# Reordering three pieces of a broadcast load at the front of a cross-attention and FFN kernel

### Which function is being tuned?

```python
def dequantize(imatrix, scales, zeros, group_size, out_dtype):
    rs = jnp.repeat(scales, group_size, axis=0)
    rz = jnp.repeat(zeros, group_size, axis=0)
    return ((imatrix.astype(rs.dtype) - rz.astype(rs.dtype)) * rs).astype(out_dtype)

# x, ctx: (32, 64, 512);  gate, up: (512, 1792);  down: (1792, 512)
x = x + cross_attention(layernorm(x), ctx, Wq, bq, Wk, bk, Wv, bv, Wo, bo)   # 8 heads
h = layernorm(x)
gate = silu(h @ dequantize(gate_w, gate_s, gate_z))
up = h @ dequantize(up_w, up_s, up_z)
x = x + (gate * up) @ dequantize(down_w, down_s, down_z)
```

### What does the change do?

SyncE's list asks for the zeros of pieces 6 and 7 at another place. Before, they were asked for as soon as the zeros of piece 3 had landed, ahead of a wait for the weights of piece 1, after which those of pieces 4 and 5 followed. After it, piece 4 is asked for behind the weights of piece 1, and pieces 5, 6 and 7 behind the weights of piece 3. The wait for the zeros of piece 3 is gone. All that stands behind in the list, `load_down(0)` first, keeps its order.

```diff
             load_zeros(3)
             sync.wait_ge(s_zgu[1], 16)
             load_zeros(2)
-            sync.wait_ge(s_zgu[3], 16)
+            sync.wait_ge(s_wgu[1], 16)
+            load_zeros(4)
+            sync.wait_ge(s_wgu[3], 16)
+            load_zeros(5)
             load_zeros(6)
             load_zeros(7)
-            sync.wait_ge(s_wgu[1], 16)
-            load_zeros(4)
-            load_zeros(5)
             load_down(0)
             load_x(6)
             load_ctx(5)
```

### Where does the old version spend its time?

How to read it: one execution, slowest core, us unless ns; L and a number is a source line. 1 busy time by engine, 2 the same in 40 slices (tenths; PEclk the granted TensorE clock), 3 DMA queues, 4 the chain that set the end, 5 groups by cost and what they waited for, 6 DMA issues and landing times.

```text
span 411.8 us, 10204 instructions
## 1 busy us (share of the span) xinstructions
PE 394.7 (96%) x3901; PEld 310.7 (75%) x3901; DVE 334.1 (81%) x587; ACT 323.3 (79%) x534; POOL 263.4 (64%) x283
## 2 busy tenths in 40 slices
PE   7788899999999999999999999999999999999994
PEld 4666677877777778777788778777788788888872
DVE  4687549889899978899898878898996768777686
ACT  2656898779678888868689788787899899999960
POOL 5763698668975866387658656575766666665550
PEclk9999999999999999999999999999999999999999
DMA  7699999976861010432312010332201002320003
GB/s 224 234 187 267 340 269 260 266 187 147 210 209 27 2 25 27 125 124 94 100 53 78 0 27 11 104 121 86 68 30 51 0 2 76 127 78 26 0 2 102
DMA packets 40250, 44.97 MB, mean 109 GB/s; under 512 B 3810, under 2 KB 29578, under 8 KB 40202
## 3 DMA queue, kind: packets, MB, share of 16 engines
q1 hardware_dynamic: 32242, 36.87, 27.3%
q0 software_dynamic: 7456, 7.34, 11.5%
q10 hardware_dynamic: 504, 0.11, 0.1%
HBM read 35.34 MB, written 8.97 MB: 108 GB/s over the span
## 4 chain that ended last, share of the span: by engine, by line
PE 72%; DVE 9%; DMA 7%; POOL 6%; issue 5%; SPq 0%; POOLq 0%; ACT 0%; DVEq 0%
PE banks L907 22%; PE banks L909 20%; PE banks L920 10%; PE banks L921 10%; DMA wgu<-in_L_ffn_up_w 3%; DVE yT L1178 3%; PE banks L794 3%; DMA yT<-in_L_ffn_down_z 3%; PE banks L851 2%; POOL hr L512 1%; PE banks L811 1%; PE banks L840 1%; POOL t_sb L499 1%; PE banks L821 1%; PE banks L829 1%
## 5 line engine op out<-in xcount | busy, mean ns | idle before, releaser
L681 ACT ACTIVATE banks<-banks,ratio 128x512 f32<-128x512 f32 x336 | 206.9, 660 | 36.2 <-PE banks L909 26.3
L1178 DVE SCALAR_TENSOR_TENSOR yT<-banks,sd,yT 128x512 f32<-128x512 f32 x208 | 153.1, 744 | 34.3 <-PE banks L921 33.9
L907 PE MATMUL banks<-xT,wgu 128*128 128x512 f32 x448 | 180.2, 402 | 0.7 <-DVE t_sb L1163 0.4
L909 PE MATMUL banks<-xT,wgu 128*128 128x512 f32 x448 | 174.9, 390 | 0.0
L499 POOL TENSOR_TENSOR t_sb<-t_sb,u_sb 128x512 f32<-128x512 f32 x56 | 74.3, 1327 | 64.8 <-DVE t_sb L1163 64.5
L907 PEld LDWEIGHTS banks<-xT,wgu 128*128 128x128 f32 x448 | 84.0, 188 | 22.5 <-issue 1.6
L909 PEld LDWEIGHTS banks<-xT,wgu 128*128 128x128 f32 x448 | 84.2, 188 | 15.9
L920 PE MATMUL banks<-hr,wd 128*128 128x512 f32 x224 | 88.2, 394 | 1.8 <-POOL hr L512 1.6
L921 PE MATMUL banks<-hr,wd 128*128 128x512 f32 x224 | 87.3, 390 | 0.0
L512 POOL TENSOR_TENSOR hr<-t_sb,hr 128x512 fp32r<-128x512 f32 x56 | 73.6, 1314 | 5.1 <-ACT hr L703 0.7
L920 PEld LDWEIGHTS banks<-hr,wd 128*128 128x128 f32 x224 | 42.0, 188 | 13.2 <-DVE yT L1178 3.0
(11 more groups left out here) (114 smaller groups left out, 377.7 us busy)
## 6 DMA issues: line engine op xcount, KB each, us to landing
wgu<-z_out SPq DMA_DIRECT2D x14, 512.0 KB, 10.0
swap_d<-xn SPq DMA_DIRECT2D x18, 256.0 KB, 2.0
x_sb<-swap_d SPq DMA_DIRECT2D x72, 64.0 KB, 2.0
x_sb<-in_x SPq DMA_DIRECT2D x16, 256.0 KB, 5.0
out<-x_sb SPq DMA_DIRECT2D x16, 256.0 KB, 2.3
wgu<-in_L_ffn_gate_w POOLq DMA_DIRECT2D x7, 512.0 KB, 12.2
wgu<-in_L_ffn_up_w POOLq DMA_DIRECT2D x7, 512.0 KB, 9.8
wd_in<-in_L_ffn_down_w SPq DMA_DIRECT2D x7, 512.0 KB, 8.7
```

The source lines that it names most:

```text
L681: act.activation(banks[:, bank, :], banks[:, bank, :], ACT.Copy, scale=ratio[:, m, g, it:it + 1]).then_inc(done[n % 2], 1)
L907: pe.matmul(banks[:, bank, :], w, xT[:, c % 2, 0, g, :], start=g == 0, stop=False, skip_group_check=True)
L909: pe.matmul(banks[:, bank, :], w, xT[:, c % 2, 1, g, :], start=False, stop=True, skip_group_check=True).then_inc(full[n % 2], 1)
L1178: dve.scalar_tensor_tensor(y, bank, sd[:, it, b:b + 1], y, ALU.mult, ALU.add).then_inc(s_free, 1)
```

### How fast was the old version?

| what | value |
|---|---|
| time, median of 3 runs | 414.74 us (412.52 to 415.07) |
| profiled execution, its span | 411.8 us |
| PE busy | 394.7 us (96%) |
| DVE, ACT, POOL busy | 334.1, 323.3, 263.4 us |
| granted TensorE clock | 1.000 |
| first FFN matmul | 40.70 us |
| zeros of pieces 6 and 7 issued | from 22.33 us, median 13.0 us to landing |
| weights of piece 1 (`s_wgu[1]`) | issued 20.85 us, 13.0 us to landing |
| weights of piece 3 (`s_wgu[3]`) | issued 28.07 us, 9.8 us to landing |
| weights of piece 2 | issued 28.89 us, 13.3 us to landing |
| zeros of piece 4 | issued 33.84 us, 8.5 us to landing |
| weights of pieces 4 and 5 | issued 42.61 and 44.04 us |

### Did it help?

Change in run time: +0.93%.

| what | before | after |
|---|---|---|
| time, median of 17 runs | 414.74 us | 419.04 us (415.67 to 425.44) |
| ratio | 1 | 1.0093, 95% interval 1.0068 to 1.0118 |
| profiled execution, span | 411.8 us | 414.4 us |
| mean granted TensorE clock | 1.000 | 0.991 |

The change makes the kernel about 0.9% slower, some 3.9 us (414.74 × 0.0093). The ratio leaves out four of the 17 executions of the changed kernel (423.08 to 425.44 us, at a mean clock of 0.978 to 0.982), so it isn't the quotient of the two medians.

The account below looks back on a forecast made before the run. The prediction took TensorE to bound the kernel and added 1.1 us for the later landing of the first down zeros: 414.7 + 1.1 = 415.8 us, range 413.0 to 419.2.

Parts of the forecast that it names:

- down zeros that land at 50.5 us behind starved queues: In SyncE's queue: if accumulations starve it, the first down zeros land at 50.5 us, giving 418.9 us; no separate chance given.
- TensorE bounds the kernel, and what counts is when it gets through the wait near 49 us.: At TensorE's 1.3 us wait for normalised x: almost never idle afterwards, so the landing of the first down zeros counts.
- Weights of piece 1 at 30 us, of piece 3 at 36.: In the crowded transfers: without 1 MB of competing zeros, piece 1 lands perhaps at 30 us, piece 3 about 36, not 37.9.
- Weights of piece 4 issued at 38.3 us, as GpSimd's wait of 4.3 us for its zeros goes: In GpSimd's list: the 4.3 us wait disappears, so piece 4's weights are issued near 38.3 us instead of 42.6.
- Down zeros land at 43 to 49 us, likeliest 47.5.: In SyncE's list: with 2.5 MB to move from about 36 us, the first down zeros land then, against 46.40 us before.
- The term: At the first down zeros' landing: likeliest 1.1 us later than before, added to the kernel's time.
- Later costs one for one.: At TensorE's wait for normalised x: later down zeros cost their full delay; earlier ones give at most 1.3 us.
- Only the landing of the down zeros counts.: At the one place touched: the first down zeros' landing decides; other waits, pieces 4 to 7, have several us of slack.
- The way to the other side: Transfers uncrowded at 24 to 34 us: down zeros land by 45 us, TensorE's 1.3 us wait vanishes, 413.4 us; no separate chance.

### Why was the prediction right in direction and bounds, and too small?

The prediction was 415.8 us, with a range of 413.0 to 419.2. Measured were 419.04 us in the median against 414.74, and a ratio of 1.0093 (1.0068 to 1.0118): some 3.9 us slower, where 1.1 us was forecast. The median lies 0.2 us inside the upper bound, and part of that is luck: the forecast had a figure near it (418.9 us) only for down zeros that land at 50.5 us behind starved queues, and they landed at 48.2 us at the latest in the traces without filler. What filled the gap was a cost that the forecast did not have.

**The main cause.** The zeros of pieces 6 and 7, 1 MB, were moved from the crowded stretch at 22 to 34 us to a place ahead of the first down weights and zeros and of ctx tile 5. These then landed up to 2 us later, TensorE stood idle for 3.1 to 4.2 us instead of 1.3, and with this idle the granted clock fell to half for some microseconds. In four traced executions where the clock stayed at full (the kernel before, the added wait alone, and the changed kernel with matmuls without use put into its idle, twice), the time from the burst of small attention matmuls (line 794) that ends the idle to the kernel's end was 362.5 to 362.6 us; in three where it fell to 0.50, it was 364.0 to 365.1 us. The clock cost 1.5 to 2.6 us in these, the late landing up to 2.1 us. Over all executions that count, the mean clock was 0.990 for the changed kernel, against 0.995 to 0.996 for the kernel before.

**That it is the order of the zeros and not the added wait** was tried both ways. The zeros moved without the wait for the weights of piece 3 gave a ratio of 1.0092 (1.0053 to 1.0132), as large a loss; the wait without moving the zeros gave 1.0006 (0.9967 to 1.0046), no loss clear of the noise. With the two zeros put behind the down pair and ctx tile 5 the ratio was 1.0005 (0.9965 to 1.0046): the idle ahead of the burst was gone, and another of 1.6 us had come.

**That the clock is a cause of its own**: 2.4 us of matmuls without use, put into the idle of the changed kernel, brought the ratio from 1.0092 (1.0050 to 1.0133) to 1.0035 (1.0000 to 1.0071) with the same transfers, at a clock of 1.00 in the trace and of 0.998 on average. With 9.6 us of such matmuls, the burst of the traced execution began 7.0 us later than before the change and the end came 7.1 us later.

Step by step (of the changed kernel there are two traces):

- *TensorE bounds the kernel, and what counts is when it gets through the wait near 49 us.* Right. Behind the burst its waits are the same before and after (1.6 us at line 920 and 1.3 us at line 877, for instance).
- *Weights of piece 1 at 30 us, of piece 3 at 36.* Near: 31.3 and 34.0 us in the first trace, 32.2 and 34.8 in the second. *Weights of piece 4 issued at 38.3 us, as GpSimd's wait of 4.3 us for its zeros goes*: 38.56 us in the first trace and 39.92 in the second, but the wait only shrank, to 2.9 and 1.7 us. And earlier weights were worth nothing to TensorE at this point.
- *Down zeros land at 43 to 49 us, likeliest 47.5.* Right: 46.1 and 48.1 us in two traces, 48.2 with the zeros moved without the wait. The term was 1.1 us later than before; it measured 1.7 and 1.8 us in the last two, and 0.3 us earlier in the first, whose front ran 2.7 us ahead by chance.
- *Later costs one for one.* This is the step that failed. It priced a longer idle by its length alone. The granted clock stood at 1.00 in all of the profile before, but nothing there showed what an idle of 3 to 4 us does, since the longest was 1.3 us at this point. After the change it was 0.50 from the end of the idle to about 55 us in the first trace, and the part behind the burst took 2.6 us more; in the second it took 1.5 us more. The Trainium skill, "TensorE: Matmul & The Clock Gate", section "Part 1: The HAM clock gate (the "warmup" mystery)", says: "the default state is throttled, and activity releases the throttle." The traces agree: 1.00 while matmuls follow each other, 0.50 behind the idle. The same section tells that the point at which the clock rises under load differs from run to run. The traces go with that, though their idles differ too (4.0 and 3.1 us): the rest of the kernel was 365.1 us in one execution and 364.0 in another of the same kernel.
- *Only the landing of the down zeros counts.* Incomplete. The x and ctx loads behind them in the queue were not followed. ctx tile 5 stands behind them in the same queue, and in the first trace it was the last to land, at 49.01 us, 2.9 us after the down zeros. There it set the idle of 4.0 us, and with the zeros moved and no added wait that of 4.2 us; in the second trace the normalised x came last, as forecast, after 3.1 us.
- *The way to the other side*, that uncrowded transfers run ahead and the idle vanishes, did not come. What stood in its favour was that 1 MB less would compete from 22 us on. From 22 to 34 us the accumulated weights took 88.7% of the engines' time for 1.63 MB, where before they had taken 65.0% for 1.23 MB and plain loads had moved 1.40 MB beside them. Taking the plain loads away sped the accumulation by 0.4 MB and lost 0.9 MB. The Trainium skill, "DMA: Bandwidth & Descriptors", section "Queues, rings and completion order", says that each DMA engine takes turns between the queues that have work for it. The two queues' shares before, 65.0% and 44.3%, go with that: both were served in the same 12 us.

What stays open is a pause of TensorE in the midst of 32 small matmuls near 19 us, which the profile puts to "issue". It was there, 1.66 to 2.04 us long, in every trace but the first one of the changed kernel, the second trace of this kernel included, and it comes ahead of all that the change moves. It makes single pairs of traces hard to compare, and no run here isolated its cause. Open is also why the kernel with the moved zeros behind ctx tile 5 was not faster on average: its one trace shows a new wait of 1.6 us in place of the 1.3, but also a slow front.

### What carries over to other kernels?

Moving a load out of a crowded stretch moves its bytes ahead of something else; before it is done, list what stands behind its new place in that queue and which of these an engine waits for. Price an idle of the matmul engine by its length and by the clock behind it: here 3 to 4 us of idle cost another 1.5 to 2.6 us. And with two traces that differ by a chance pause, compare the time from a common event to the end, not only the spans.

### What did the runs show of the hardware?

- Plain loads (SyncE's queue) beside the accumulating ones (GpSimd's queue, which adds weights to what lies in SBUF) added much: 220 GB/s before against 183 in the changed kernel's second trace, from 22 to 36 us, at a share of the DMA engines of 1.12 and 1.04. These are the rows of that stretch, before and then changed (busy us of PE, PEld, DVE, ACT, POOL, clock, DMA share, GB/s):

```profile
22.00:36.00 14.00, 12.06 (x274) 8.60 (x275) 11.71 (x30) 8.68 (x14) 8.23 (x12) 1.00 1.12 220
```

```profile
22.00:36.00 14.00, 12.23 (x278) 8.75 (x275) 11.92 (x30) 8.73 (x14) 8.40 (x12) 1.00 1.04 183
```

- A load asked for 3.6 us later in the same queue landed at the same time: 46.4 us, 7.3 us after it was asked for instead of 11.0.
- A MB of accumulated weights took 6.3 us of all 16 DMA engines from 22 to 34 us before the change, and a MB of plain loads in the same stretch 3.8 us (worked out from 1.23 MB at a share of 65.0% and 1.40 MB at 44.3%).
- A pause of 2.04 us of TensorE among small matmuls near 19 us went with a clock of 0.55 and 0.59 from 20 to 28 us in one execution, while pauses of 1.66 to 1.75 us at the same point left it at 1.00 in six others.
